# Graph layer with edges in gathered blocks and counted lists: nine blocks to a list in place of eight, and bodies written out

## The diff under test

A body has nine blocks in place of eight. The split of the edges becomes 291 blocks and 30 lists in 32 bodies: 29 bodies of nine blocks, and ten blocks in the first and the last two. The packs of a list are spread over the first nine blocks of a body, at most two to a block beyond the opening one. Every body is written out, so that block numbers are constants on all engines but GpSimd, whose gather loop over eight buffers stays; rings are indexed by the block's number.

```diff
--- before.py
+++ after.py
@@ -21,6 +21,7 @@
 EPS = 1e-5
 DMA = 16
 
+BODY = 9
 LIST_TILES = 30
 LIST = LIST_TILES * P
 GROUP_CHUNKS = 2
@@ -91,11 +92,18 @@
     NP = CHUNKS * P
     BLOCKS = -(-E // BLOCK)
     GROUPS = -(-BLOCKS // P)
-    BODIES = 4
-    while BODIES * TILES * BLOCK + (BODIES - 2) * LIST < E:
+    BODIES = E // (BODY * BLOCK + LIST)
+    while True:
+        LISTS = BODIES - 2
+        STD = -(-(E - LISTS * LIST) // BLOCK)
+        if STD <= BODIES * BODY + BODY // 2:
+            break
         BODIES += 1
-    STD = BODIES * TILES
-    LISTS = BODIES - 2
+    SIZES = [BODY] * BODIES
+    for n in range(abs(STD - BODIES * BODY)):
+        SIZES[(n * (BODIES - 1)) % BODIES] += 1 if STD > BODIES * BODY else -1
+    STARTS = [sum(SIZES[0:k]) for k in range(BODIES)]
+    assert sum(SIZES) == STD and min(SIZES) >= 8
     LIST_BLOCK = STD
     COLUMNS = max(BLOCKS, -(-(STD * TILES + (LISTS + 1) * LIST_TILES) // TILES)) * TILES
     ALL_BLOCKS = COLUMNS // TILES
@@ -106,8 +114,8 @@
     SLICES = -(-LIST_TILES // SLICE)
     EDGE_TILES = -(-E // P)
     PADS = EDGE_TILES * P - E
-    assert CHUNKS % GROUP_CHUNKS == 0 and SLICES * SLICE == LIST_TILES and SLICES == TILES - 2 and ALL_BLOCKS <= GROUPS * P and STD <= BLOCKS
-    assert LAST_PACK == 2 and KINDS * WORDS + SLICE * KINDS <= 512 and LISTS % 2 == 1
+    assert CHUNKS % GROUP_CHUNKS == 0 and SLICES * SLICE == LIST_TILES and SLICES < BODY - 1 and ALL_BLOCKS <= GROUPS * P and STD <= BLOCKS
+    assert LAST_PACK == 2 and KINDS * WORDS + SLICE * KINDS <= 512
     PREP_LISTS = LISTS + 1
     PREP = PREP_LISTS * LIST_TILES
     FULL = E // BLOCK
@@ -522,22 +530,18 @@
 
 
 
-            if isinstance(k, int) and not 0 < k <= LISTS:
+            spread_out = ((-2, -1, 0), (1,), (2, 3), (4,), (5, 6), (7,), (8, 9), (10, 11), (12, 13))
+            if not 0 < k <= LISTS or i >= len(spread_out):
                 return []
-            return ((-2, -1, 0), (1, 2), (3, 4), (5, 6), (7,), (8, 9), (10, 11), (12, 13))[i]
+            return spread_out[i]
 
         def main_stretch(eng, body):
 
 
 
 
-            for k in range(3):
-                body(k, k % 2, counts=True, consumes=k > 0, finishes=k > 1)
-            with eng.Fori(3, LISTS - 1, 2) as k:
-                body(k, 1, counts=True, consumes=True, finishes=True)
-                body(k + 1, 0, counts=True, consumes=True, finishes=True)
-            body(LISTS, 1, counts=False, consumes=True, finishes=True)
-            body(LISTS + 1, 0, counts=False, consumes=False, finishes=True)
+            for k in range(BODIES):
+                body(k, k % 2, counts=k < LISTS, consumes=0 < k <= LISTS, finishes=k > 1)
 
         def all_engines(eng, stretch, settle, nodes, general):
 
@@ -698,8 +702,8 @@
                              a_parts[:, slot, 0:n, :, :]).then_inc(A3_stored[slot], DMA)
 
             def body(k, r, counts, consumes, finishes):
-                for i in range(TILES):
-                    s = k * TILES + i
+                for i in range(SIZES[k]):
+                    s = STARTS[k] + i
                     hold(sp, z_ready, s)
                     sp.sem_inc(go, 1)
                     if isinstance(s, int) and s == 0:
@@ -709,13 +713,13 @@
                             load_window(t, t)
                         load_list(0)
                     if not beyond(s + ROWS_RING - 1, STD) and not (isinstance(s, int) and s == 0):
-                        load_src(s + ROWS_RING - 1, (i + ROWS_RING - 1) % ROWS_RING)
+                        load_src(s + ROWS_RING - 1, (s + ROWS_RING - 1) % ROWS_RING)
                     if not beyond(s + 3, STD):
-                        load_meta(s + 3, (i + 3) % RING)
-                        load_at(s + 3, (i + 3) % RING)
-                        load_window(s + 3, (i + 3) % RING)
+                        load_meta(s + 3, (s + 3) % RING)
+                        load_at(s + 3, (s + 3) % RING)
+                        load_window(s + 3, (s + 3) % RING)
                     if isinstance(k, int) and k == 0:
-                        for q in range(i * QUADS // TILES, (i + 1) * QUADS // TILES):
+                        for q in range(i * QUADS // SIZES[0], (i + 1) * QUADS // SIZES[0]):
                             if q == 0:
                                 load_again(0, 0)
                             if q + 1 < QUADS:
@@ -732,7 +736,7 @@
                     if i == 6 and counts:
                         load_list(k + 1)
                         store_slots(k)
-                    if i == 7 and counts and not (isinstance(k, int) and k == 0):
+                    if i == SIZES[k] - 1 and counts and not (isinstance(k, int) and k == 0):
                         open_list(k, 1, r)
 
             def stretch():
@@ -1040,15 +1044,15 @@
                     spread_slots(k, d, r, j + 2)
 
             def body(k, r, counts, consumes, finishes):
-                for i in range(TILES):
-                    s = k * TILES + i
+                for i in range(SIZES[k]):
+                    s = STARTS[k] + i
                     if isinstance(s, int) and s == 0:
                         spread_one_hots(0, 0)
                         spread_one_hots(1, 1)
                     if not (isinstance(s, int) and s == 0):
-                        copy_sums(s - 1, (i - 1) % RING)
+                        copy_sums(s - 1, (s - 1) % RING)
                     todo = steps_in(k, i)
-                    hidden(s, i)
+                    hidden(s, s % ROWS_RING)
                     for j in todo[:1]:
                         step_list(k, 0, 1 - r, j)
                     if finishes and i == 0:
@@ -1058,9 +1062,9 @@
                         nc.scalar.activation(list_diag[:, :], ident[:, :], ACT.Copy,
                                              scale=count_all[:, bass.ds(k + (STD - 2), 1)]).then_inc(list_diag_ready, 1)
                     if not beyond(s + 2, STD):
-                        spread_one_hots(s + 2, (i + 2) % RING)
+                        spread_one_hots(s + 2, (s + 2) % RING)
                     if isinstance(k, int) and k == 0:
-                        for q in range(i * QUADS // TILES, (i + 1) * QUADS // TILES):
+                        for q in range(i * QUADS // SIZES[0], (i + 1) * QUADS // SIZES[0]):
                             high_again(q, q % 2)
                             mid_again(q, q % 2)
                     for j in todo[1:]:
@@ -1419,14 +1423,14 @@
 
                 at = dve.value_load(list_row[0:1, 0, bass.ds(k - 2, 1)], min_val=0, max_val=NP - P)
                 dve.wait_ge(list_turned, k - 1)
-                dve.wait_ge(sum_added, k * TILES + 1)
+                dve.wait_ge(sum_added, STARTS[k] + 1)
                 to = sumT[:, bass.ds(at, P)]
                 nc.vector.tensor_tensor(to, to, list_out_ps, ALU.add).then_inc(list_added, 1)
                 dve.wait_ge(list_added, k - 1)
 
             def body(k, r, counts, consumes, finishes):
-                for i in range(TILES):
-                    s = k * TILES + i
+                for i in range(SIZES[k]):
+                    s = STARTS[k] + i
                     if isinstance(s, int) and s == 0:
                         one_hots(0, 0)
                         one_hots(1, 1)
@@ -1435,8 +1439,8 @@
                     if counts and i < SLICES:
                         find_digits(k, i)
                     if not beyond(s + 2, STD):
-                        one_hots(s + 2, (i + 2) % RING)
-                    pre_hidden(s, i)
+                        one_hots(s + 2, (s + 2) % RING)
+                    pre_hidden(s, s % ROWS_RING)
                     if finishes and i == 0:
                         sum_list(k, r)
                     if counts and i == 6:
@@ -1715,7 +1719,7 @@
             def turn_slots(k, r):
 
                 pe.wait_ge(slots_read, k + 1)
-                pe.wait_ge(sum_added, k * TILES + 6)
+                pe.wait_ge(sum_added, STARTS[k] + 6)
                 pe.sem_inc(go, 1)
                 for a in range(2):
                     last = nc.tensor.transpose(turned_ps[:, a * P:(a + 1) * P], slot_meta[:, r, a, :], ident[:, :])
@@ -1762,7 +1766,7 @@
 
                 pe.wait_ge(list_copied, k - 1)
                 pe.wait_ge(list_diag_ready, k - 1)
-                pe.wait_ge(sum_out, 2 * (k * TILES + 1))
+                pe.wait_ge(sum_out, 2 * (STARTS[k] + 1))
                 nc.tensor.matmul(list_out_ps, w2_sb[:, :], list_sum[:, :], start=True, stop=False)
                 nc.tensor.matmul(list_out_ps, bias_wide[:, 1, :], list_diag[:, :], start=False,
                                  stop=True).then_inc(list_turned, 1)
@@ -1778,18 +1782,18 @@
                     scatter_slots(k, d, r, PACKS - 1)
 
             def body(k, r, counts, consumes, finishes):
-                for i in range(TILES):
-                    s = k * TILES + i
+                for i in range(SIZES[k]):
+                    s = STARTS[k] + i
                     if isinstance(s, int) and s == 0:
```

(8 more changed lines are left out.)

## The program it belongs to

```python
def _layernorm(x, axis=-1, eps=1e-05):
    m = jnp.mean(x, axis=axis, keepdims=True)
    v = jnp.var(x, axis=axis, keepdims=True)
    return (x - m) / jnp.sqrt(v + eps)
...
# x (12500, 128) float32; src, dst (412500,) int32, sorted by dst; edge_weight (412500,)
    def _L0_gnn_ref(x, edge_index, edge_attr, W1, b1, W2, b2):
        row, col = (edge_index[0], edge_index[1])
        x_i = x[row] * edge_attr[:, None]
        x_j = x[col]
        combined = jnp.concatenate([x_i, x_j], axis=1)
        h = jax.nn.relu(combined @ W1 + b1)
        messages = h @ W2 + b2
        out = jnp.zeros((x.shape[0], messages.shape[1]), dtype=messages.dtype)
        out = out.at[col].add(messages)
        return out
    edge_index = jnp.stack([src, dst])
    x = _layernorm(x + _L0_gnn_ref(x, edge_index, edge_weight, L0_gnn_W1, L0_gnn_b1, L0_gnn_W2, L0_gnn_b2), axis=-1)
    return x
```

## Baseline

| What | Value |
|---|---|
| Time, median of 3 | 3262.04 us (3251.54 to 3273.74) |
| The profiled execution, its own time / span | 3261.8 us / 3259.9 us |
| TensorE busy | 2704.0 us (83%) |
| VectorE busy | 2576.9 us (79%) |
| ScalarE busy | 1972.1 us (60%) |
| GpSimd busy | 2164.2 us (66%) |
| DMA, 16 engines | mean 223 GB/s, 726.08 MB |
| Chain that ended last | DVE 33%, PE 19%, issue 16%, SPq 16%, DMA 9% |

### Its profile

The page is one execution under the profiler, slowest core; times in us unless marked ns, Lnnn a source line. Parts: engine busy times, 40 slices in busy tenths (PEclk is TensorE's granted clock), DMA queues, the critical chain, the costliest instruction groups (busy, mean ns, idle before and its releaser), DMA issues.

```text
span 3259.9 us, 104532 instructions
## 1 busy us (share of the span) xinstructions
PE 2704.0 (83%) x33561; PEld 2515.6 (77%) x33561; DVE 2576.9 (79%) x7445; ACT 1972.1 (60%) x4209; POOL 2164.2 (66%) x2288
## 2 busy tenths in 40 slices
PE   6544899888888888888888888988888898888883
PEld 5433888888788888888888888888878888888882
DVE  3755888888788888888888888888888788888766
ACT  4433666666566666656656666666656566666667
POOL 3734667776676767667776777776767677777760
PEclk8755999999899999989999999999999989999995
DMA  8756788888788878788888888888888888888855
GB/s 250 239 152 189 218 223 226 235 236 237 219 235 221 238 215 237 217 229 223 234 221 232 231 226 232 225 233 233 239 232 234 223 226 227 231 220 230 231 152 157
DMA packets 932899, 726.08 MB, mean 223 GB/s; under 512 B 196490, under 2 KB 893064, under 8 KB 932161
## 3 DMA queue, kind: packets, MB, share of 16 engines
q1 hardware_dynamic: 859226, 566.72, 62.5%
q0 software_dynamic: 71680, 146.94, 16.8%
q10 hardware_dynamic: 1383, 4.95, 0.4%
HBM read 677.72 MB, written 40.56 MB: 220 GB/s over the span
## 4 chain that ended last, share of the span: by engine, by line
DVE 33%; PE 19%; issue 16%; SPq 16%; DMA 9%; DVEq 3%; ACT 3%; POOL 0%; ACTq 0%; POOLq 0%
DVE arrays L1395 8%; DVE arrays L1192 7%; PE bank L1733 5%; DVE arrays L1385 4%; PE bank L1671 4%; DVE arrays L1377 4%; DMA b_part<-B_tab 3%; DMA arrays<-slot_tab 3%; SPq L613 3%; PE bank L1746 3%; PE bank L1757 2%; SPq L659 2%; SPq L624 2%; DVE arrays L1181 2%; SPq L634 2%
## 5 line engine op out<-in xcount | busy, mean ns | idle before, releaser
L863 POOL DMA_INDIRECT rows<-A_tab,src_now x2240 | 2145.9, 958 | 954.6 <-issue 651.3
L1671 PE MATMUL bank<-arrays 128*128 128x64 f32 x4480 | 617.6, 297 | 122.5 <-DVE sumT L1202 111.0
L1671 PEld LDWEIGHTS bank<-arrays 128*128 128x128 f32 x4480 | 590.5, 213 | 135.9 <-issue 118.9
L1733 PE MATMUL bank<-spare,arrays 128*128 128x128 bf16 x9900 | 659.2, 226 | 33.5 <-DVE arrays L1395 32.9
L1733 PEld LDWEIGHTS bank<-spare,arrays 128*128 128x128 bf16 x9900 | 617.5, 102 | 46.4 <-issue 43.2
L1395 DVE SCALAR_TENSOR_TENSOR arrays<-bank,spare,arrays 128x128 f32<-128x128 f32 x1650 | 462.5, 341 | 198.4 <-PE bank L1733 195.3
L995 ACT ACTIVATE arrays<-arrays 128x1024 f32<-128x1024 f32 x280 | 296.0, 1057 | 524.0 <-DVE arrays L1192 495.2
L1192 DVE SCALAR_TENSOR_TENSOR arrays<-rows,meta_now,bank 128x128 f32<-128x128 f32 x2240 | 600.2, 338 | 0.9 <-PE bank L1661 0.9
L1757 PE MATMUL bank<-arrays 128*128 128x128 f32 x3300 | 461.7, 284 | 0.0
L1661 PE MATMUL bank<-b_part,spread 64*128 64x128 bf16 x6720 | 254.5, 226 | 195.3 <-DVE arrays L1192 152.3
L1757 PEld LDWEIGHTS bank<-arrays 128*128 128x128 f32 x3300 | 405.1, 194 | 3.8 <-issue 0.8
(11 more groups left out here) (157 smaller groups left out, 2878.9 us busy)
## 6 DMA issues: line engine op xcount, KB each, us to landing
spare<-A_tab SPq DMA_DIRECT2D x396, 768.0 KB
arrays<-slot_tab SPq DMA_DIRECT2D x396, 256.0 KB
rows<-A_tab,src_now POOLq DMA_INDIRECT x2240
at_row<-at_tab SPq DMA_DIRECT2D x560, 64.0 KB
b_part<-B_tab SPq DMA_DIRECT2D x560, 48.0 KB
spare<-A_tab SPq DMA_DIRECT2D x66, 192.0 KB
B_tab<-arrays SPq DMA_DIRECT2D x24, 384.0 KB, 2.8
A_tab<-spare SPq DMA_DIRECT2D x24, 384.0 KB, 2.7
```

Source lines behind the costliest of these rows:

```text
L863: nc.gpsimd.indirect_dma_start(out=rows[:, slot, t, :], out_offset=None, in_=A_tab, in_offset=bass.IndirectOffsetOnAxis(ap=src_now[:, slot ...
L1671: last = nc.tensor.matmul(win_ps[:, 0:WINDOW], hid[:, slot % 2, t, :], onehot[:, slot, t, :], start=(t == 0), stop=(t == TILES - 1))
L1733: last = nc.tensor.matmul(a_ps[:, j, :], a_spread[:, at_ring(r, q, 2), c, j * P:(j + 1) * P], a_pack[:, slot, 2 * j + c, part, :], start=( ...
```

## Timing with the edit

The kernel now needs 2.9% less time.

The changed kernel took 3170.07 us, median of 4 runs (3166.49 to 3173.9), against 3267.89 us for the kernel before (4 runs, 3251.54 to 3277.05): a ratio of 0.9706 with a 95% interval of 0.9662 to 0.975, faster by 2.9%. The forecast was 3190 us.

The account below looks back on a forecast made before the run. Consumers set the pace before, GpSimd's gathers after the change: 3262 us plus 109 us of added gathers, less 205 us of GpSimd waits, plus some 25 us of remaining waits, about 3190 us, range 3135 to 3285 us.

Parts of the forecast that it names:

- The loop's heads: VectorE's idle time at the loop's head, 3.4 us a turn: writing the bodies out saves about 1.7 us a body.
- The ninth block: It costs VectorE about 3.0 us; consumers then need some 88 us a body, GpSimd 89.4 us, so GpSimd becomes the limit.
- The sum: Whole kernel: 3262 + 109 us of gathers - 205 us of GpSimd waits, plus some 25 us of waits staying: about 3190 us.
- The tail: Some five more blocks with no list to count, at 9.9 us each, give back 50 us.
- By bodies: 29 steps of 90 to 91 us in place of 32 of 86.3 us save 120 to 150 us; 50 us given back.
- The way to slower: Stalls at a body's change stay, a ninth block costs consumers 10.7 us, body 96 us: about 3330 us; slower had chance 0.13.

## Looking back

### Why the prediction was right

**The main cause.** The change turned GpSimd's waits into gathers. Before, VectorE, TensorE and SyncE set the pace (33%, 19% and 16% of the chain that ended last), 86.3 us for a body of eight blocks and a list, while GpSimd needed 79.4 us (64 gathers of 1.24 us) and waited for the rest. Afterwards a body has nine blocks, GpSimd needs 89.8 us for its 72 gathers, waits for nothing in the steady stretch, and the lists, 30 in place of 33, are done under it. GpSimd's waits over the whole run fell by 219 us, its gathers and their issue grew by 126 us, and the span fell by 93.5 us. Two parts of the change let the other engines keep up with it: with the bodies written out and nothing else changed the kernel took 3209.6 us, which is 55 of the 94 us that the changed kernel gains on 19 runs of the kernel before (median 3264.4 us); the other 40 us came with the rest of the change, nine blocks to a list above all. That the gathers are the limit now was shown from both sides: with one gather of eight left out the changed kernel took 3010.6 us, 160 us less, and with 0.375 us of GpSimd work added to each block it took 107.5 us more, whereas the same instruction moved the kernel before by nothing measurable (ratio 1.0009, 0.9987 to 1.0031). Forecast and runs agree on this mechanism.

**The loop's heads.** The forecast gave 1.7 us a body to them, from VectorE's idle time at the head, 3.4 us in each turn of two bodies. With the bodies written out and nothing else changed, a body went from 86.3 to 84.7 us, and the kernel to 3209.6 us. This step was right, and it is about half of the gain: 55 of 94 us, 38 to 71 us by the interval. The Trainium skill, "Advanced Engine Details and Errata", section "Control Flow Timing", gives a compare-and-branch about 108 ns, which does not cover the measured 3.4 us; what fills the rest no run here shows.

**The ninth block.** The forecast was that the other engines would need 88 us for a body of nine, 3.0 us more for the block. With seven gathers to a block, so that GpSimd is out of the way, they took 86.1 us, against 84.7 us for eight blocks with no loop: some 1.5 us more. That kernel also moves an eighth less of gathered data and lays the lists' packs differently, so the 1.5 us is not the block's price alone. It lies below GpSimd's 89.8 us, and the step held: a list is the dear part of a body for these engines, a block is the dear part for GpSimd. The forecast took the 3.0 us from VectorE and called it the busiest consumer; TensorE's busy share on the page before was higher (83% against 79%), and what a block costs TensorE was not worked out.

**The sum.** The forecast added 109 us for 88 gathers, took off 205 us of GpSimd's waits and kept 25 us of waits at the lists' changes: 3190 us. Measured were 126 us for the gathers and 219 us of waits gone, so the kernel is 20 us faster than forecast. The 17 us more for the gathers fits issue time that had been booked as waits: an issue gap that the profile shows averages 0.307 us before and 0.305 us after, but 2122 of 2240 gathers have one in the kernel before and 2299 of 2328 in the changed one, and 89 gaps are some 27 us. The rest of the gathers stand behind a wait; that their issue passes under it is argued, not shown. Of the waits, those after 440 us fell from 199 to 2.7 us: the 205 us were sized well, the 25 us that were to stay at the lists' changes don't stay, and 23 us more went in the opening, which the forecast left out.

**The tail, an error that another covered.** By bodies the forecast was 120 to 150 us saved and 50 us given back by five more blocks behind the last list's counting. Bodies are told here by VectorE's copy of a list's slots, once a list. Measured: the steps between the first and the last copy take 2604.1 in place of 2763.1 us (159 us saved), the part before the first copy 264.5 in place of 289.6 us (25 us saved), and the part after the last one 297.8 in place of 207.2 us (90.6 us given back). The opening's 25 us were not in the forecast; with the bodies written out alone the first copy still came at 286.8 us, so most of them go with the first body of ten blocks. In the tail the forecast missed what the full ring of gathered rows had been worth. Gathers after the last slots' copy, GpSimd's line in that stretch, first the kernel before, then the changed one:

```profile
3052.70:3168.40 115.70, 84.70 (x90) 0.93 0.74 196
```

```profile
2868.60:3073.50 204.90, 155.14 (x164) 0.72 0.53 143
```

And VectorE's reading of the gathered rows up to that copy, in the same order:

```profile
L1192 DVE SCALAR_TENSOR_TENSOR arrays<-rows,meta_now,bank x2104: 326/339/347, 183.0 to 3046.6; 128x128 f32<-128x128 f32 x192
```

```profile
L1196 DVE SCALAR_TENSOR_TENSOR arrays<-rows,meta_now,bank x2152: 326/339/349, 177.6 to 2860.3; 128x128 f32<-128x128 f32 x196
```

Before, 2240 - 90 = 2150 gathers had been issued and 2104 tiles read: GpSimd was 46 gathers ahead, close to six blocks. In the changed kernel it is 2164 against 2152, one and a half blocks. So 74 gathers more are left for the tail, 34 of them the lost lead, some 42 us. The bodies, 89.8 us each in place of the forecast 90 to 91 us, and the opening made up for it: that the sum by bodies, 70 to 100 us, holds the measured 93.5 us is partly luck.

**The way to slower** was that the stalls at a body's change stay and a ninth block costs a full 10.7 us, 3330 us in all. A body took 89.8 us, not the 96 us of this rival (nine blocks of 86.3 / 8 us would make 97 us): VectorE's waits for slots and windows fell, from 112 us of 1500 before to 19.4 us after. With seven gathers to a block, where the gathers no longer limit, they are back at 71.6 us. This fits slack that the gathers leave to the other engines and that hides most of these waits.

### What to carry to other kernels

An engine that shows waits on everybody else, none of its own making and a busy share of 66% can be the next limit: its true need is busy time plus issue time for each piece, here 1.24 us and not 0.95 us. Where two kinds of work can trade places and each loads another engine, shift work toward the engine that waits until its waits are gone; the gain is then its waits less the work moved to it (here 219 less 126 us), and ends there. Count the lead too: buffers that a slow consumer kept full are empty at the end of a kernel whose producer is the limit, and the tail then pays for them.

### What the runs showed of the hardware

In the steady stretch and in the tail a gather of 128 rows cost GpSimd nearly the same, though the DMA engines were loaded very differently. Its line in the tail of the changed kernel (2980 to 3080 us) and, for contrast, in the opening (150 to 230 us), and all engines' windows of the steady stretch and of that tail (sums with counts, granted clock, DMA share, GB/s):

```profile
L867 POOL DMA_INDIRECT rows<-A_tab,src_now x75 | 70.9, 945 | 22.8 <-issue 22.8
```

```profile
L867 POOL DMA_INDIRECT rows<-A_tab,src_now x30 | 30.9, 1030 | 46.2 <-DMA src_now<-col_src 34.0 <-issue 8.2 <-DVE arrays L1196 4.0
```

```profile
1000.00:2500.00 1500.00, 1311.65 (x17037) 1231.36 (x17038) 1241.65 (x3618) 941.07 (x2008) 1135.87 (x1195) 0.94 0.84 228
2980.00:3080.00 100.00, 61.32 (x422) 56.11 (x422) 27.72 (x100) 26.12 (x55) 70.85 (x75) 0.50 0.26 67
```

With the DMA engines 26% busy a gather took 945 ns, at 84% it took 951 ns, each with 0.30 us of issue. In the opening it took 1030 ns on the mean; why, no run here shows. The Trainium skill, "Perfetto Trace Analysis", section "DMA Instruction — SWDGE (GPSIMD)", says that for such an instruction the profiler's end is the end of descriptor generation and not of the data's arrival; the rows of the steady stretch and the tail agree, in that the duration does not follow the DMA engines' load. In the same tail TensorE, busy 61 of 100 us with waits between the blocks for VectorE, which waited for gathered rows, was granted 0.50 of its clock, the 1.2 GHz level, against a mean of 0.94 in the steady stretch, where it was busy 1312 of 1500 us; the end of the kernel behind the last gather took 93.9 us against 92.5 us before.

In the steady stretch a wait for gathered rows did not carry their name: VectorE's idle time before the line that reads them stood under "issue" (95.6 us), and only its going away with seven gathers and its growing with the added instruction (147.3 us) showed what it was.
